# Self attention with plain fp32 value matmuls in two column tiles, two head pairs per turn and scores ten steps ahead

## The edit

A turn of the loop now holds four units: two pairs of heads of batch 0, then the same two pairs of batch 1, so five turns instead of ten. Probabilities and values are no longer split. The transposed probabilities are copied once, in fp32, by ScalarE for the first head and by VectorE for the second, and the mixing is one plain fp32 matmul for each head and slice, with 64 weight columns, the first head to output rows 0 to 63 and the second to rows 64 to 127. A transposition step handles one slice of one head, the heads in turn; the mixing of a unit is issued in two bursts of eight such matmuls. Values are projected for two pairs at once, in fp32r matmuls of 256 columns, and copied once by ScalarE. The output projection adds the two pairs in the bank, and VectorE adds half as many results to X. Scores run ten steps ahead instead of five, with the probabilities of two units held; key and query weights of the second pair have their own tiles, and GpSimd splits them as before.

```diff
-        MISC = [[("q", 1, 7), ("v", 1, 6), ("sums", -1, 7), ("outa", -1, 6), ("k", 2, 7), ("outb", -1, 6)],
...
-        STEPS1 = {0: "q", 1: "v", 6: "k"}
...
+        LEAD = 10
...
+        MISC = [[("k", 2, 6), ("q", 2, 7), ("v", 2, 6), ("sums", 0, 7), ("out", -2, 7)],
...
-        vH = sba("vH", [P, B, 2, KC, P])
-        vL = sba("vL", [P, B, 2, KC, P])
-        pr = sba("pr", [P, 2, QT, S], F32)
...
-        pH, pL = sba("pH", [P, 4, S]), sba("pL", [P, 4, S])
...
+        V1 = sba("V1", [P, B, KC, 2 * P], F32)
+        pr = sba("pr", [P, 2, 2, QT, S], F32)
+        PT = sba("PT", [P, 8, S], F32)
...
-            def high_p(i, k):
-                reach(act, q["t"], i * 16 + k + 1)
-                reach(act, q["pv"], i * 16 + k - 3)
-                copy(pH[:, k % 4, :], bank[2 + k % 2]).then_inc(q["ph"], 1)
...
+            def first_heads1(i, v, k):
+
+                reach(act, q["t"], i * 32 + 8 * v + k + 1)
+                if k % 4 == 0:
+                    reach(act, q["pv"], i * 8 + 2 * v - 1 + k // 4)
+                copy(PT[:, k, :], bank[2]).then_inc(q["ph"], 1)
...
+            def values1(i, v):
+
+                if not inside(i, v + 2, 4, UNITS):
+                    return
+                b, half = (v + 2) % 4 // 2, v % 2
+                ps = arrived(act, 0, i, v, "v")
+                take(0, "v", copy(V1[:, b, 2 * half:2 * half + 2, :], ps.rearrange("p (k d) -> p k d", k=2)))
...
-            def low_p(i, k):
-                reach(dve, q["ph"], i * 16 + k + 1)
-                dve.tensor_tensor(pL[:, k % 4, :], bank[2 + k % 2], pH[:, k % 4, :].bitcast(F32), ALU.subtract)\
-                    .then_inc(q["pd"], 1)
...
+            def second_heads1(i, v, k):
+
+                reach(dve, q["t"], i * 32 + 8 * v + k + 1)
+                if k % 4 == 1:
+                    reach(dve, q["pv"], i * 8 + 2 * v - 1 + k // 4)
+                dve.tensor_copy(PT[:, k, :], bank[3]).then_inc(q["pd"], 1)
...
+                        o, t = ps[:, j * 2 * P:(j + 1) * 2 * P], b * QT + 2 * m + j
+                        cols = slice(t * P, (t + 1) * P)
+                        pe.matmul(o, nTh[:, cols], wh1["v"][:, :, :], start=(j == 0), stop=False, skip_group_check=True)
+                        pe.matmul(o, nTh[:, cols], wl1["v"][:, :, :], start=False, stop=False, skip_group_check=True)
+                        pe.matmul(o, nTl[:, cols], wh1["v"][:, :, :], start=False, stop=False, skip_group_check=True)
+                        ins = pe.matmul(o, nT3[:, cols], w31["v"][:, :, :], start=False, stop=True,
                                         skip_group_check=True)
...
-                o = bank[4 + b]
-                pe.matmul(o, vH[:, b, h, j, :], pH[:, k % 4, :], start=(k % 8 == 0), stop=False)
-                pe.matmul(o, vL[:, b, h, j, :], pH[:, k % 4, :], start=False, stop=False)
-                pe.matmul(o, vH[:, b, h, j, :], pL[:, k % 4, :], start=False, stop=(k % 8 == 7))\
-                    .then_inc(q["pv"], 1)
...
+            def mix1(i, v, half):
+
+                if not inside(i, v, 4, UNITS):
+                    return
+                b, m = v % 4 // 2, v % 2
+                if half == 0:
+                    reach(pe, q["o"], i * 4 + v - 1)
+                    if m == 0:
+                        gone(pe, 0, i, v - 1, "v")
+                reach(pe, q["ph"], i * 16 + 4 * v + 2 * half + 2)
+                reach(pe, q["pd"], i * 16 + 4 * v + 2 * half + 2)
+                for j in (2 * half, 2 * half + 1):
+                    for h in range(2):
+                        ins = pe.matmul(bank[4 + m][64 * h:64 * h + 64, :], V1[:, b, j, m * P + 64 * h:m * P + 64 * h + 64],
+                                        PT[:, 2 * j + h, :], start=(j == 0), stop=(j == KC - 1))
+                ins.then_inc(q["pv"], 1)
...
+            def project1(i, v):
+
+                if not inside(i, v - 2, 4, UNITS):
+                    return
+                turn, w = i + (v - 2) // 4, (v - 2) % 4
+                b, half = w // 2, w % 2
+                ps = use(pe, 0, i, v, "out")
+                reach(pe, q["o"], turn * 4 + 2 * b + 2)
+                if w == 0:
+                    reach(pe, q["rawo"], turn * 16 + 16)
+                for n in range(2):
+                    t = 2 * half + n
+                    for m in range(2):
+                        ins = pe.matmul(ps[:, n * C:(n + 1) * C], oT[:, 2 * b + m, t * P:(t + 1) * P], wo1[:, m, :],
+                                        start=(m == 0), stop=(m == 1))
+                finish(0, "out", ins)
...
+                for v in range(4):
+                    for k in range(8):
+                        scores1(i, 8 * v + k + LEAD)
+                        turn1(i, v, k)
+                        if k == 0:
+                            inputs1(i, v, "k")
+                        if k == 1:
+                            mix1(i, v - 1, 1)
+                        if k == 2:
+                            inputs1(i, v, "q")
+                        if k == 3:
+                            inputs1(i, v, "v")
+                        if k == 5:
+                            mix1(i, v, 0)
+                            spread_sums(0, i, v)
+                        if k == 7:
+                            project1(i, v)
 
...
             inputs1(0, -2, "k")
-            inputs1(0, -1, "v")
-            inputs1(0, -1, "q")
-            turned(1, 1)
+            inputs1(0, -2, "q")
+            inputs1(0, -2, "v")
             scores1(0, 0)
             scores1(0, 1)
-            for k in range(2, 5):
-                scores1(0, k)
             inputs1(0, -1, "k")
-            sweep(pe, PAIRS, self_attention)
-            mix1(PAIRS - 1, 14)
+            scores1(0, 2)
+            scores1(0, 3)
+            inputs1(0, -1, "q")
+            scores1(0, 4)
+            scores1(0, 5)
+            inputs1(0, -1, "v")
+            for s in range(6, LEAD):
+                scores1(0, s)
+            turned(1, 1)
+            sweep(pe, TURNS, self_attention)
+            mix1(TURNS - 1, 3, 1)
             turn_norm(2, 0)
-            mix1(PAIRS - 1, 15)
-            spread_sums(0, PAIRS, 0)
-            project(0, PAIRS, 0, 0)
-            project(0, PAIRS, 0, 1)
-
-
-
-            gone(pe, 0, PAIRS, 0, "outa")
-            gone(pe, 0, PAIRS, 0, "outb")
```

More of the change, by code:

```diff
@@ L73, in cross_attention_block_kernel @@
         cT4 = sb("cT4", [P, EC, B, 4, 32])
[L76 to L82, removed]
+        raw1 = {n: sb("raw_" + n, [P, 2, P]) for n in ("q", "k", "v")}
+        raw1t = {n: sb("rawt_" + n, [P, 2, P]) for n in ("q", "k", "v")}
+        wh1 = {n: sb("wh_" + n, [P, 2, P], F32R) for n in ("q", "k", "v")}
+        wl1 = {n: sb("wl_" + n, [P, 2, P], F32R) for n in ("q", "k", "v")}
+        w31 = {n: sb("w3_" + n, [3 * CT, 2, P], F32R) for n in ("q", "k", "v")}
+        raw, rawt, wh, wl, w3 = ({n: t[:, 0, :] for n, t in kind.items()} for kind in (raw1, raw1t, wh1, wl1, w31))
         first = ExitStack()
@@ L270, in exact @@
                     for name, rel, bk in MISC[a]:
-                        if 0 <= w_ + rel < UNITS and bk == b6:
+                        if 0 <= w_ + rel < UNITS and bk == here:
                             n += 1
@@ L276, in shared @@
             if isinstance(i, int):
-                return b6, exact(B * i + v)
-            return b6, i * 6 + (exact(B * 2 + v) - 12)
+                return here, exact(PER[a] * i + v)
+            each = PER[a] * sum(bk == here for _, _, bk in MISC[a])
+            return here, i * each + (exact(PER[a] * 2 + v) - 2 * each)
         def use(pe, a, i, v, kind):
@@ L332, in _, with load_weights, load_self, load_out @@
                          allow_slow_non_contiguous=True).then_inc(loaded_small, 16)
[L335 to L341, removed]
+            q, r = at[0], at[1]
+            def load_weights(i, n, src, m, done):
+                cols = bass.ds(i * 2 * P + m * P, P)
+                sp.dma_start(raw1[n][:, m, :], src[0:P, cols]).then_inc(done, 16)
+                for k in range(3):
+                    sp.dma_start(raw1t[n][k * CT:(k + 1) * CT, m, :], src[P:C, cols]).then_inc(done, 16)
+            def load_self(i):
+                for m in range(2):
+                    reach(sp, q["w"], i * 16 + 8 * m - 8)
+                    for n in ("q", "k"):
+                        load_weights(i, n, A[f"L1_xattn_a1_w{n}"], m, q[("raw", "raw1")[m]])
+                reach(sp, q["wv"], i * 8)
+                for m in range(2):
+                    load_weights(i, "v", A["L1_xattn_a1_wv"], m, q["rawv"])
+            def load_out(i):
+                if not isinstance(i, int) or i > 0:
+                    gone(sp, 0, i, 1, "out")
+                sp.dma_start(wo1[:, :, :], A["L1_xattn_a1_wo"][bass.ds(i * 2 * P, 2 * P), :]
+                             .rearrange("(m p) n -> p m n", p=P)).then_inc(q["rawo"], 16)
+            def load_cross(i):
+                reach(sp, r["wv"], i * 2)
                 for n in ("q", "k", "v"):
```

(207 more changed lines are left out.)

241 lines of the change are left out of this document (124 added, 117 removed).

## The program it belongs to

```python
def _attention(x, ctx, wq, wk, wv, wo, bo):          # self attention: ctx is x
    q = (x @ wq).reshape(B, N, HEADS, DHEAD).transpose(0, 2, 1, 3)
    k = (ctx @ wk).reshape(B, M, HEADS, DHEAD).transpose(0, 2, 1, 3)
    v = (ctx @ wv).reshape(B, M, HEADS, DHEAD).transpose(0, 2, 1, 3)
    sim = jnp.einsum('bhid,bhjd->bhij', q, k) * SCALE
    attn = jax.nn.softmax(sim, axis=-1)
    out = jnp.einsum('bhij,bhjd->bhid', attn, v)
    out = out.transpose(0, 2, 1, 3).reshape(B, N, INNER)
    return out @ wo + bo
n = _layer_norm(x, ln1_g, ln1_b)
x = x + _attention(n, n, a1_wq, a1_wk, a1_wv, a1_wo, a1_bo)
```

## The kernel as it stood

| | |
|---|---|
| time, median of 3 runs | 858.73 us (857.17 to 861.06) |
| profiled execution, its own time | 857.66 us |
| its span, mean granted clock | 855.6 us, 0.946 |
| TensorE matmul busy | 778.7 us (91%) |
| VectorE busy | 653.8 us (76%) |
| ScalarE busy | 544.8 us (64%) |
| GpSimd busy | 166.3 us (19%) |
| chain that ended last, by engine | PE 81%, DVE 12%, issue 4%, ACT 2% |

### One profiled run, no edit

The page is one execution under the profiler, slowest core; times in us unless marked ns, Lnnn a source line. Parts: engine busy times, 40 slices in busy tenths (PEclk is TensorE's granted clock), DMA queues, the critical chain, the costliest instruction groups (busy, mean ns, idle before and its releaser), DMA issues.

```text
span 855.6 us, 16865 instructions
## 1 busy us (share of the span) xinstructions
PE 778.7 (91%) x4694; PEld 665.0 (78%) x4694; DVE 653.8 (76%) x1659; ACT 544.8 (64%) x1576; POOL 166.3 (19%) x422
## 2 busy tenths in 40 slices
PE   7979999547999999999999999966799999999678
PEld 6569999545778888888888888855688998899567
DVE  6868888885888788888788888876677777777742
ACT  5279998335877887887788788743454455444421
POOL 4212221150120202102020210040322222221100
PEclk9999999856999999999999999996899999999969
DMA  3200000030000000000000000010001000000001
GB/s 87 36 2 2 2 1 1 1 90 0 8 14 21 0 20 0 20 9 11 20 0 20 0 20 4 1 40 0 8 25 31 25 21 21 21 21 4 1 0 32
DMA packets 29235, 13.70 MB, mean 16 GB/s; under 512 B 7474, under 2 KB 28974, under 8 KB 29198
## 3 DMA queue, kind: packets, MB, share of 16 engines
q1 hardware_dynamic: 29198, 13.26, 6.0%
HBM read 12.58 MB, written 0.66 MB: 15 GB/s over the span
## 4 chain that ended last, share of the span: by engine, by line
PE 81%; DVE 12%; issue 4%; ACT 2%; POOL 0%; DVEq 0%; POOLq 0%; ACTq 0%
PE bank L1543 10%; PE bank L1552 8%; PE bank L1404 6%; PE bank L1501 5%; PE bank L1565 4%; PE bank L1567 4%; PE bank L1566 4%; PE bank L1477 2%; PE bank L1480 2%; PE bank L1478 2%; PE bank L1479 2%; PE bank L1633 2%; PE bank L1394 2%; PE bank L1677 2%; PE bank L1487 2%
## 5 line engine op out<-in xcount | busy, mean ns | idle before, releaser
L1122 DVE TENSOR_TENSOR pL<-bank,pH 128x512 fp32r<-128x512 f32 x160 | 110.1, 688 | 25.5 <-ACT pH L592 20.5
L767 ACT ACTIVATE pr<-bank,nmax 128x512 f32<-128x512 f32 x160 | 110.4, 690 | 23.8 <-DVE nmax L1117 21.4
L824 ACT ACTIVATE P<-bank,nmax 128x154 f32<-128x154 f32 x160 | 60.2, 389 | 84.7 <-DVE nmax L1177 84.7
L1117 DVE TENSOR_REDUCE nmax<-bank 128x1 f32<-128x512 f32 x160 | 108.9, 680 | 6.5 <-PE bank L1543 4.3
L592 ACT ACTIVATE pH<-bank 128x512 fp32r<-128x512 f32 x160 | 95.3, 596 | 13.5 <-PE bank L1552 11.6
L1552 PEld LDWEIGHTS bank<-ident,pr 128*128 128x128 f32 x640 | 79.9, 141 | 21.5 <-issue 0.2
L1552 PE MATMUL bank<-ident,pr 128*128 128x128 f32 x640 | 96.2, 273 | 0.0
L1543 PE MATMUL bank<-kS,qS 128*128 128x512 f32 x160 | 74.6, 466 | 5.0 <-DVE qS L1102 3.0
L1565 PE MATMUL bank<-pH,vH 128*128 128x512 f32 x160 | 76.9, 480 | 0.0
L515 POOL COPY rsp<-rden 128x512 f32<-128x512 f32 x40 | 24.6, 616 | 241.0 <-DVE rden L1077 241.0
L1501 PE MATMUL bank<-w_o,oT 128*128 128x160 f32 x320 | 60.6, 313 | 9.6 <-DVE vZ2t L1201 3.9
(11 more groups left out here) (271 smaller groups left out, 2061.3 us busy)
## 6 DMA issues: line engine op xcount, KB each, us to landing
raw_o<-in_L_xattn_a_wo SPq DMA_DIRECT2D x20, 80.0 KB, 1.9
raw_q<-in_L_xattn_a_wq SPq DMA_DIRECT2D x20, 64.0 KB, 1.9
raw_k<-in_L_xattn_a_wk SPq DMA_DIRECT2D x20, 64.0 KB, 1.9
raw_v<-in_L_xattn_a_wv SPq DMA_DIRECT2D x20, 64.0 KB, 1.9
rawt_q<-in_L_xattn_a_wq SPq DMA_DIRECT2D x60, 16.0 KB, 1.7
X<-in_x SPq DMA_DIRECT2D x1, 640.0 KB, 4.2
f1raw<-in_L_xattn_ff_w SPq DMA_DIRECT2D x1, 640.0 KB, 4.0
rawt_k<-in_L_xattn_a_wk SPq DMA_DIRECT2D x10, 64.0 KB, 1.9
```

The source lines that it names most:

```text
L767: act.activation(pr[:, k // 4 % 2, k % 4, :], bank[k % 2], ACT.Exp, bias=nmax[:, k // 4 % 2, k % 4:k % 4 + 1], accum_out=den[:, k // 8 % B ...
L824: ins = act.activation(P2[:, k % 2, 2 * j + h, 0:T], bank[j][:, h * T:(h + 1) * T], ACT.Exp, bias=nmax2[:, k % 2, 2 * j + h:2 * j + h + 1] ...
L1117: dve.tensor_reduce(nmax[:, k // 4 % 2, k % 4:k % 4 + 1], bank[k % 2], AX.X, ALU.max, negate=True)\
L1122: dve.tensor_tensor(pL[:, k % 4, :], bank[2 + k % 2], pH[:, k % 4, :].bitcast(F32), ALU.subtract)\
```

## A guess before measuring

TensorE, busy 79.88 of 80 us, was taken to set the pace in self attention. Net -0.3 us a unit, -6 over 20 units, some 4 more for the fill, about 3 back at the norm: -5, 854 us, range 832 to 888.

## Timing with the edit

The edit saved 3.3% of the run time.

The changed kernel takes 830.03 us (median of 4 runs, 826.99 to 833.27) against 857.95 us for the kernel before beside it; the ratio is 0.967, with a 95% interval of 0.9624 to 0.9715.

The account below looks back on a forecast made before the run.

Parts of the forecast that it names:

- +1.1 us a unit: Mixing in self attention on TensorE: sixteen plain fp32 matmuls, about 7.3 us a unit allowed instead of 6.2.
- The case of 132 us more: Mixing in self attention, column tiles not overlapping at all: 6.6 us more a unit, about 986 us.
- the waits of the score matmuls for the exponentials: Score weight loads in self attention: waits of 25.0 us over 20 units should halve, -0.6 us a unit.
- The mechanism of the half price: Mixing matmuls: two column tiles run side by side, so 13.9 us in turn becomes about 7.0 a unit.
- A unit before: Self attention before the change: one head pair of one batch costs what its matmuls add up to, about 18.7 us.
- a lighter ScalarE and VectorE: Self attention: both busy about four fifths of the time, so losing the probabilities' split is worth nothing by itself.
- The values: Value projection on TensorE: eight matmuls of 256 columns take about 0.9 us instead of 1.74, -0.8 a unit.
- Laying the output projection in one go: Projection in self attention on TensorE, in one go instead of two: -0.2 us a unit.
- The fill: Start of self attention: ten scores ahead lengthen the fill by some 4 us.
- the change to the next part: End of self attention: the norm behind it starts under the last mixing and gives back about 3 us.
- the edges: Both ends of self attention: fill some 4 us longer, norm behind it giving back about 3 us.
- tile changes: TensorE in self attention: changes of tile cost +0.2 us a unit.

## Looking back

### Why the prediction was wrong

**The main cause.** The kernel became faster because mixing probabilities with values became cheap on TensorE, and because ScalarE and VectorE were relieved at the same time. A plain fp32 matmul with 512 columns takes 0.43 us when it has 64 weight columns; eight of them, issued in two bursts of four that take 1.87 us each, make 3.74 us a unit (one head pair of one batch), where the three fp32r products took 6.2: 49 us less over 20 units. With the weights widened to 128 columns, the sum of both heads then standing in every output row instead of each head in its own, a burst of four matmuls grew from 1.87 to 3.44 us and the kernel took 882.7 us, 53 us more than the 830.0 of the change and slower than the 857.2 before. The other half shows in the old kernel: with one of its three products left out, 37 us of TensorE's work, and the splitting of the probabilities kept, it came down by 14 us only, to 844.2, with VectorE busy 85% of the time. That the new mixing needed the relief too is an inference from this; the changed kernel was not run without it.

**The step that failed: the number of matmuls.** The forecast said that mixing would cost 1.1 us a unit more. It priced a plain fp32 matmul of 512 columns rightly, at 0.87 us in turn (0.86 measured with 128 weight columns) or about half of that if overlapped, but counted sixteen of them a unit. A unit has four key slices and two heads, so eight: the 320 instructions in the trace are two for each of 160 matmuls, over 20 units. The term "+1.1 us a unit" for the mixing should have been 3.74 - 6.2 = -2.5, that is 49 us less over 20 units instead of 22 more. The case of 132 us more, with no overlap at all, came from the same count: eight matmuls in turn would be 6.9 us a unit, hardly more than the 6.2 before.

**Waits were mis-sized, in the other direction.** The forecast let the waits of the score matmuls for the exponentials halve (-0.6 us a unit), because VectorE does half as much for the probabilities. They grew: the weight loads' waits in front of the scores from 25.0 to 48.8 us, and the score matmuls' own idle time, which overlaps with these, from 5.0 to 20.5 us. A burst of 1.87 us lets ScalarE run dry, for 1.66 us in the unit looked at; then its copies of keys and queries, with exponentials between and behind them, come in a row, and TensorE waits for them. Two runs show it. With ScalarE's key copies moved into that gap the kernel took 809.3 us, with the bursts cut in two, which also issues half of the matmuls two steps earlier, 808.3 us, each some 21 us less than the change. So the change left about 21 us on the table, and the forecast's two wrong terms partly cancel: with the right count alone it would have said about 783 us, 47 less than measured. That it came within 24 us is luck in part.

**The mechanism of the half price was wrong as well.** The forecast took it that matmuls of the two heads overlap because they use different column tiles. With the order turned round, so that matmuls in a burst follow each other in the same tile except at one place, the time stayed at 831.0 us and the distance at 0.43 us. The Trainium skill, on the page "TensorEngine Tiling (Array Packing)", section "Theoretical Speedup", gives up to 2 times for a dimension of at most 64, and its section "Key Properties" has different tiles work in parallel; the factor of two agrees with 0.43 against 0.86 us here, but no gain from a neighbour in the other tile shows. What the trace shows instead is that the two instructions of one narrow matmul start together, while those of a wide one start 0.43 us apart; why the chip does so was not shown.

**What was right.** A unit before was put at 18.7 us; the trace has 18.59 (mean of twelve units). That a lighter ScalarE and VectorE are worth nothing by themselves was not tested alone, but with the weights widened, so that eight matmuls at 0.86 us make 6.9 us a unit, and both engines lightened the kernel was slower than before, at 882.7 us. The values came down by 0.5 us a unit for a forecast of 0.8 (1.74 to 1.21 us). Laying the output projection in one go, forecast to save 0.2 us a unit, saved about 0.1: its eight instructions take 1.08 us, the two groups of four before 0.51 and 0.66; and TensorE now waits in front of it for ScalarE's copy of the reciprocals, 4.9 us between 240 and 540 us. The fill cost 9 us more (first projection to first transposition, 19.1 to 28.2 us; forecast 4) and the change to the next part gave back 9 (from the end of the last mixing in front of the norm's transpositions to the first query projection, 19.1 to 10.1 us; forecast 3), so the edges add up to nothing, as forecast within 1 us. With scores eight steps ahead instead of ten the kernel took 829.1 us, so the last two steps of lead are no part of the gain.

**The ledger.** Over 20 units the mixing saves 49 us and the values 11, together 60. The kernel gained 28. Of the 32 us between, the two runs above account for 21 as waits behind the bursts. Of the remaining 11, about 7 are the way into a burst: four transpositions and the step to what follows take 0.53 us in front of a burst and 0.36 in front of a projection, 0.17 us more at 40 bursts, or 0.34 a unit where the forecast allowed 0.2 for tile changes. With weights of 128 columns the same way took 0.43 us, so only a part of it belongs to the narrow tile; the rest was not taken apart. Some 4 us stay open.

### What to carry to other kernels

Count the matmuls by the loops (slices times heads) and check against the unit of work before pricing them; a factor of two there outweighs any doubt about the price. Where a plain fp32 matmul needs only 64 weight columns, keep it at 64: padding it to 128 doubles it. When the work of the engine that sets the pace is grouped into bursts, look at what the other engines can do in a burst with the buffers they have, and place work that needs nothing from the burst there.

### What the runs showed of the hardware

- A plain fp32 matmul of 512 columns took 0.43 us with 64 weight columns and 0.86 us with 128, measured from start to start inside a burst at full granted clock (1.00 from 240 to 520 us in both runs). The price did not depend on whether the next matmul used the same column tile or the other one.
- The two instructions of a narrow plain fp32 matmul started together in the trace (at 408.48, 408.96, 409.39 and 409.82 us, two each).
- Fp32r matmuls of 256 columns took hardly longer than those of 128 (starts 0.12 us apart against 0.11), so half as many of double width made the same values in seven tenths of the time (1.21 us against 1.74).
- Four transpositions and the step to the next instruction took 0.36 us in front of fp32r matmuls, 0.53 us in front of plain fp32 matmuls with 64 weight columns and 0.43 us in front of those with 128 (404.86 to 405.29 us).
